# Two attention layers: tile-by-tile norm placement, and fillers and early value steps between the waits for the first layer's copies

**Profiler page.** How to read it: one execution, slowest core, us unless ns; L and a number is a source line. 1 busy time by engine, 2 the same in 40 slices (tenths; PEclk the granted TensorE clock), 3 DMA queues, 4 the chain that set the end, 5 groups by cost and what they waited for, 6 DMA issues and landing times.

```text
span 125.5 us, 2857 instructions; the slowest of 8 cores (121.4 to 125.5 us)
## 1 busy us (share of the span) xinstructions
PE 110.7 (88%) x1121; PEld 90.9 (72%) x1121; DVE 56.1 (45%) x156; ACT 65.0 (52%) x160; POOL 39.8 (32%) x77
## 2 busy tenths in 40 slices
PE   0489999967979989999999999897989999989981
PEld 0357778856767778899777767775759889878970
DVE  4562248958550347104345777643116401243422
ACT  5885546195858371446186266847736341060430
POOL 5867858940000029029159990000003000000000
PEclk9999999999999999999999999589999999999999
DMA  3839735465999995000025673000000000000001
GB/s 93 167 107 216 245 115 186 137 194 84 83 303 305 272 358 234 5 0 3 0 60 186 195 214 77 0 0 0 5 0 0 0 5 0 0 3 0 5 0 63
DMA packets 6960, 12.30 MB, mean 98 GB/s; under 512 B 1529, under 2 KB 4949, under 8 KB 6947
## 3 DMA queue, kind: packets, MB, share of 16 engines
q1 hardware_dynamic: 5123, 8.46, 23.0%
q0 software_dynamic: 1392, 2.68, 7.2%
q10 hardware_dynamic: 432, 0.98, 4.9%
HBM read 7.27 MB, written 0.20 MB: 59 GB/s over the span
## 4 chain that ended last, share of the span: by engine, by line
PE 70%; DMA 9%; POOL 8%; ACT 5%; issue 2%; DVE 2%; SPq 1%
PE bank L953 9%; PE bank L886 7%; PE bank L968 7%; PE bank L961 6%; PE bank L903 6%; PE bank L791 5%; POOL k_aug L266 4%; PE bank L1055 3%; DMA q_aug<-st_r 3%; PE bank L1047 3%; PE bank L859 3%; DMA k_aug<-pick 3%; PE bank L824 3%; DMA tables<-in_tables 3%; POOL q_aug L266 3%; PE bank L942 3%
## 5 line engine op out<-in xcount | busy, mean ns | idle before, releaser
L485 DVE TENSOR_REDUCE neg_max<-bank 98x2 f32<-98x392 f32 (+1 forms) x36 | 20.9, 605 | 8.9 <-PE bank L859 5.7
L369 POOL TENSOR_TENSOR rstd<-veps,half_pow 128x1 f32<-128x1 f32 x8 | 4.4, 555 | 40.5 <-DVE veps L433 40.1
L968 PE MATMUL bank<-tables 128*128 128x256 bf16 x79 | 12.1, 298 | 4.7 <-DMA tables<-in_tables 4.7
L664 ACT ACTIVATE PT<-bank 98x392 f32<-98x392 f32 (+1 forms) x30 | 14.1, 512 | 3.3 <-PE bank L886 3.0
L886 PE MATMUL bank<-q_aug,k_aug 127*98 127x196 f32 (+1 forms) x96 | 14.8, 274 | 0.1
L886 PEld LDWEIGHTS bank<-q_aug,k_aug 127*98 127x98 f32 (+1 forms) x96 | 12.2, 185 | 1.2 <-ACT PT L664 0.6
L968 PEld LDWEIGHTS bank<-tables 128*128 128x128 bf16 x79 | 8.3, 105 | 6.4 <-issue 4.7
L859 PE MATMUL bank<-k_aug,q_aug 127*98 127x196 f32 x48 | 10.2, 296 | 2.0 <-DMA k_aug<-pick 1.1
L953 PE MATMUL bank<-yT,w_up 128*128 128x256 f32 (+1 forms) x48 | 10.9, 381 | 0.1
L953 PEld LDWEIGHTS bank<-yT,w_up 128*128 128x128 f32 (+1 forms) x48 | 8.9, 189 | 1.8 <-DVE yT L500 0.6
L655 ACT ACTIVATE q_aug<-bank 4x784 fp32r<-4x784 f32 (+1 forms) x12 | 7.0, 583 | 6.1 <-PE bank L868 6.0
(11 more groups left out here) (106 smaller groups left out, 187.7 us busy)
## 6 DMA issues: line engine op xcount, KB each, us to landing
w_up<-in_w_up SPq DMA_DIRECT2D x2, 768.0 KB, 10.0
k_aug<-st POOLq DMA_DIRECT2D x18, 64.0 KB, 2.4
w_mix<-in_w_mix SPq DMA_DIRECT2D x1, 900.0 KB, 14.7
q_aug<-st SPq DMA_DIRECT2D x12, 64.0 KB, 2.7
q_aug<-st POOLq DMA_DIRECT2D x12, 64.0 KB, 2.3
q_aug<-st_r SPq DMA_DIRECT2D x12, 56.0 KB
q_aug<-st_r POOLq DMA_DIRECT2D x12, 56.0 KB, 2.3
w_rel<-in_w_rel SPq DMA_DIRECT2D x2, 324.0 KB, 5.6
```

What stands on the lines that cost most here:

```text
L485: v.tensor_reduce(dst, src.rearrange("p (r m) -> p r m", r=2), AX.X, ALU.max, negate=True).then_inc(S["max"], 1)
L664: s.activation(PT[0:rows, p % PT_SLOTS, 0:m], bank[P2_BANK[p % 3]][0:rows, 0:m], ACT.Exp).then_inc(S["exp"], 1)
L968: t_.matmul(bank[b][row:128, 0:2 * 128], ident_16[:, row:128], ident_16[:, :], start=True, stop=True)
```

**Old kernel.**

| what | value |
|---|---|
| time, median of 2 runs | 131.11 us (128.06 and 134.17) |
| the profiled execution: its own time, span of its slowest core (6) | 127.38 us, 125.5 us |
| spans of cores 0 to 7 | 123.1, 123.7, 124.8, 121.9, 121.4, 122.4, 125.5, 122.1 us |
| granted clock of cores 0, 1, 2, 6 | 0.986 |
| granted clock of cores 3, 4, 5, 7 | 1.000 |
| core 1, 22 to 26 us: granted clock | 0.57 |
| core 2, 22 to 26 us: granted clock | 0.70 |
| core 6, 22 to 26 us, and 79 to 84 us: granted clock | 1.00, 0.66 |
| core 4, 22 to 26 us, and 79 to 84 us: granted clock | 1.00, 1.00 |
| busy on core 6: PE, DVE, ACT, POOL | 88%, 45%, 52%, 32% |
| chain that ended last, by engine | PE 70%, DMA 9%, POOL 8%, ACT 5%, DVE 2% |

**Computes.**

```python
def attention_layer(x):                       # twice, with different weights and EPS
    h = layernorm(x) * n1_w + n1_b
    win = window_partition(h, 14)             # zero padded after the norm
    q, k, v = heads(win @ qkv_w + qkv_b)
    attn = (q * HD ** -0.5) @ k.T + rel_h(q) + rel_w(q)
    out = softmax(attn) @ v
    x = x + window_unpartition(out @ proj_w + proj_b)
    h2 = layernorm(x) * n2_w + n2_b
    return x + gelu(h2 @ lin1_w + lin1_b) @ lin2_w + lin2_b
x = attention_layer(x, L0)
x = attention_layer(x, L1)
x = fourier_mix(x, L2)
x = fourier_mix(x, L3)
```

**Patch.** Norms: TensorE transposes tile by tile into two pairs of banks, with a signal for each transpose, and VectorE and ScalarE place each tile with an instruction of 128 columns. In the second layer VectorE norms tile 0 right behind the moments of tile 0, ahead of the statistics of tile 1. The fillers around the transposes change from 10, 4 to 6, 2, 3 (norm 1, first layer), from 17, 6 to 0, 14, 3 (norm 1, second layer) and from 5, 4, 6 to 3, 3, 3 (norm 2, both layers). In the first layer, four of the six value steps move ahead of the attention loop; behind them TensorE waits for the first quad's key and query copies of SyncE's queue, then of GpSimd's, then for the bias copies of SyncE's queue, with 3 fillers behind each wait.

```diff
 OUT_BANK = (2, 3)
-TURN_BANK = (4, 5)
+TURN_BANK = (((0, 1), (4, 5)), ((4, 5), (0, 1)))
 DOWN_BANK = (6, 7)
...
 LEAD = 2
+EARLY = 4
 NEG_SLOTS = 6
 PT_SLOTS = 10
-FILL = ((10, 17), (4, 6), 2, 0, (5, 4), (6, 6), 0, 0, (8, 4))
+FILL = (((6, 2), (0, 14)), (3, 3), 2, 0, (3, 3), (3, 3), 0, 0, (8, 4))
 PAD_SOURCE = 8
...
 
-        PER = dict(stats1=2, stats2=2, aggr1=2, aggr2=2, veps1=2, veps2=2, rstd1=2, rstd2=2, xn1=2, xn2=2, xT_mm=2, xT_dve=1, xT_act=1,
+        PER = dict(stats1=2, stats2=2, aggr1=2, aggr2=2, veps1=2, veps2=2, rstd1=2, rstd2=2, xn1=2, xn2=2, xT_mm=4, xT_dve=2, xT_act=2,
                    a_mm=3, qk_full=3, q_nat=2, qk_hi=3, qk_lo=3, scaled=2, pad_scaled=1, pad_high=1, pad_signed=1, pad_value=1,
...
                    s_mm=18, max=18, mt_mm=UNITS, neg=UNITS, st_mm=15, exp=15, pv=UNITS, o_copy=3,
-                   z_mm=3, inv_sum=3, o_tok=3, oT_mm=3, oT=3, proj=2, x1=2, x2=2, x2_mm=2, x2_dve=1, x2_act=1,
+                   z_mm=3, inv_sum=3, o_tok=3, oT_mm=3, oT=3, proj=2, x1=2, x2=2, x2_mm=4, x2_dve=2, x2_act=2,
                    up=MC, gelu=MC, down=2,
...
 
-            def norm(l, k):
-
-                for t in range(TILES):
-                    need(dve, f"rstd{k}", l, t + 1)
-                    if k == 2:
-                        need(dve, "x1", l, t + 1)
-                    elif l:
-                        need(dve, "x2", l - 1, t + 1)
-                    v.tensor_scalar(xn[:, k - 1, t, :], x[:, t, :], moments[:, k - 1, t, 0:1], rstd[:, k - 1, t:t + 1],
-                                    ALU.subtract, ALU.mult).then_inc(S[f"xn{k}"], 1)
+            def norm(l, k, t):
+
+                need(dve, f"rstd{k}", l, t + 1)
+                if k == 2:
+                    need(dve, "x1", l, t + 1)
+                elif l:
+                    need(dve, "x2", l - 1, t + 1)
+                v.tensor_scalar(xn[:, k - 1, t, :], x[:, t, :], moments[:, k - 1, t, 0:1], rstd[:, k - 1, t:t + 1],
+                                ALU.subtract, ALU.mult).then_inc(S[f"xn{k}"], 1)
 
...
             def place_x(l):
-                need(dve, "xT_mm", l, 1)
                 dve.wait_ge(ld_norm, 16)
-                v.tensor_scalar(xT[:, 0, 0:TOK], bank[0][:, 0:TOK], affine[:, l, 0, 0:1], affine[:, l, 1, 0:1], ALU.mult, ALU.add)\
-                    .then_inc(S["xT_dve"], 1)
+                for t in range(TILES):
+                    need(dve, "xT_mm", l, 2 * t + 1)
+                    v.tensor_scalar(xT[:, 0, 128 * t:128 * t + 128], bank[TURN_BANK[0][t][0]][:, 0:128], affine[:, l, 0, 0:1],
+                                    affine[:, l, 1, 0:1], ALU.mult, ALU.add).then_inc(S["xT_dve"], 1)
 
...
             def place_y(l):
-                need(dve, "x2_mm", l, 1)
-                v.tensor_scalar(yT[:, 0, :], bank[TURN_BANK[0]][:, 0:TOK], affine[:, l, 2, 0:1], affine[:, l, 3, 0:1], ALU.mult, ALU.add)\
-                    .then_inc(S["x2_dve"], 1)
+                for t in range(TILES):
+                    need(dve, "x2_mm", l, 2 * t + 1)
+                    v.tensor_scalar(yT[:, 0, 128 * t:128 * t + 128], bank[TURN_BANK[1][t][0]][:, 0:128], affine[:, l, 2, 0:1],
+                                    affine[:, l, 3, 0:1], ALU.mult, ALU.add).then_inc(S["x2_dve"], 1)
 
...
                         tile_moments(0, 1, t)
-                norm(l, 1)
+                if l == 0:
+                    norm(0, 1, 0)
+                norm(l, 1, 1)
                 if l == 0:
...
                     tile_moments(l, 2, t)
-                norm(l, 2)
+                for t in range(TILES):
+                    norm(l, 2, t)
                 place_y(l)
...
                         tile_moments(l + 1, 1, t)
+                        if t == 0:
+                            norm(l + 1, 1, 0)
                 else:
...
             def place_x(l):
-                need(act, "xT_mm", l, 2)
                 act.wait_ge(ld_norm, 16)
-                s.activation(xT[0:KR, 1, 0:TOK], bank[1][0:KR, 0:TOK], ACT.Identity, bias=affine[0:KR, l, 1, 1:2],
-                             scale=affine[0:KR, l, 0, 1:2]).then_inc(S["xT_act"], 1)
+                for t in range(TILES):
+                    need(act, "xT_mm", l, 2 * t + 2)
+                    s.activation(xT[0:KR, 1, 128 * t:128 * t + 128], bank[TURN_BANK[0][t][1]][0:KR, 0:128], ACT.Identity,
+                                 bias=affine[0:KR, l, 1, 1:2], scale=affine[0:KR, l, 0, 1:2]).then_inc(S["xT_act"], 1)
 
...
             def place_y(l):
-                need(act, "x2_mm", l, 2)
-                s.activation(yT[0:KR, 1, :], bank[TURN_BANK[1]][0:KR, 0:TOK], ACT.Identity, bias=affine[0:KR, l, 3, 1:2],
-                             scale=affine[0:KR, l, 2, 1:2]).then_inc(S["x2_act"], 1)
+                for t in range(TILES):
+                    need(act, "x2_mm", l, 2 * t + 2)
+                    s.activation(yT[0:KR, 1, 128 * t:128 * t + 128], bank[TURN_BANK[1][t][1]][0:KR, 0:128], ACT.Identity,
+                                 bias=affine[0:KR, l, 3, 1:2], scale=affine[0:KR, l, 2, 1:2]).then_inc(S["x2_act"], 1)
 
...
 
-            def transposes(l, k, banks, ready, done):
-                for t in range(TILES):
-                    need(pe, ready, l, t + 1)
-                    for g, (c0, rows) in enumerate(((0, KD), (KD, KR))):
-                        last = t_.transpose(bank[banks[g]][0:rows, 128 * t:128 * t + 128], xn[:, k, t, c0:c0 + rows], ident[:, :])
-                        if t == TILES - 1:
-                            last.then_inc(S[done], 1)
+            def transposes(l, k, t, ready, done):
+                need(pe, ready, l, t + 1)
+                for g, (c0, rows) in enumerate(((0, KD), (KD, KR))):
+                    t_.transpose(bank[TURN_BANK[k][t][g]][0:rows, 0:128], xn[:, k, t, c0:c0 + rows], ident[:, :]).then_inc(S[done], 1)
 
...
                 if n == 0:
-                    need(pe, "xT_dve", l, 1)
-                    need(pe, "xT_act", l, 1)
+                    need(pe, "xT_dve", l, 2)
+                    need(pe, "xT_act", l, 2)
                     need(pe, "scaled", l, 2)
...
                 if f == 0:
-                    need(pe, "x2_dve", l, 1)
-                    need(pe, "x2_act", l, 1)
+                    need(pe, "x2_dve", l, 2)
+                    need(pe, "x2_act", l, 2)
                     pe.wait_ge(ld_up[l], 16)
...
             for l in range(LAYERS):
-                keep_warm(3, FILL[0][l])
-                transposes(l, 0, (0, 1), "xn1", "xT_mm")
-                keep_warm(7, FILL[1][l])
+                for t in range(TILES):
+                    keep_warm(3, FILL[0][l][t])
+                    transposes(l, 0, t, "xn1", "xT_mm")
+                keep_warm(3, FILL[1][l])
                 project(l, 0)
...
                 keep_warm(5, FILL[8][l])
+                if l == 0:
+                    for step in range(EARLY):
+                        value_step(0, step)
+                    for way in ("sp", "pool"):
+                        pe.wait_ge(qk_in[way][0], 16 * sum(c[0] != "r" and c[2] == 0 for c in COPIES[way]))
+                        keep_warm(5, 3)
+                    pe.wait_ge(r_in["sp"][0], 16 * sum(c[0:2] == ("r", 0) for c in COPIES["sp"]))
+                    keep_warm(5, 3)
                 for i in range(UNITS + LEAD + 3):
...
                         if i < 2 and t < P1_TILES[i]:
-                            value_step(l, P1_TILES[0] * i + t)
+                            if l or P1_TILES[0] * i + t >= EARLY:
+                                value_step(l, P1_TILES[0] * i + t)
                         elif i < LEAD:
...
                     residual_before_down(l, t)
-                keep_warm(0, FILL[4][1])
-                transposes(l, 1, TURN_BANK, "xn2", "x2_mm")
-                keep_warm(0, FILL[5][l])
+                for t in range(TILES):
+                    transposes(l, 1, t, "xn2", "x2_mm")
+                    keep_warm(3, (FILL[4][1], FILL[5][l])[t])
                 for f in range(MC):
```

**Effect.** The changed kernel took 130.4 us (median of 11 runs, 129.6 to 138.33), the kernel before 128.08 (median of 10, 126.02 to 134.17). The median of the nine undisturbed executions is 130.24 us. The profiled execution took 133.09 us; its slowest core (7) had the granted clock at 0.50 from about 29 to 50 us, so the other seven cores are read here.

The account below looks back on a forecast made before the run. TensorE was busy 88% of the span, but the data's own path was taken to count where the change acts. Terms 0.9 - 0.6 + 0.2 + 0.8 gave +1.3 (-0.5 with first-layer dip); from 128.06, forecast 128.8 us, range 126.4 to 131.0.

Parts of the forecast that it names:

- slower by over 2%: Whole kernel: outcome given a chance of 0.20, beside 0.70 for within 2% and 0.10 for faster by over 2%.
- the first layer's norm with its fillers: First layer, norm 1: two ScalarE placements replace one, about +0.2 us; no term for the fillers.
- the block ahead of the attention loop: First layer, core 4: value steps and fillers start scores about 1.5 us later, partly hidden by second quad's picks; +0.5 to +1.1.
- the second norm: Norm 2, both layers: smaller last placement and tile 1's transposes no longer queuing save about 0.3 us each, -0.6 in all.
- a dip of its granted clock at 79 to 84 us: Slowest core before: claimed to be one with the second layer's clock dip, which the change leaves.
- The saving: First layer, cores 1 and 2: new work fills the long wait, saving about 1 us if the clock stays at full.
- The second layer's norm: Second layer, first norm: VectorE takes tile 1's statistics 1.4 us later, behind tile 0's norm; net loss 0.9 us.
- The sum: All terms: +1.3 us for a core without a dip, -0.5 for one with the first layer's dip.

**Why the prediction was wrong.**

The forecast was 128.8 us, 0.7 above the run it started from, with within 2% the likeliest. The time of 130.4 us lies in its range, but the change cost 2.7% by the ratio (1.9 to 3.4), several times what was forecast; slower by over 2% had been given a chance of 0.2. The step that failed is the first layer's norm with its fillers: the forecast counted 0.2 us for a second placement and put the fillers (matmuls whose results nobody reads) that the change takes away there at nothing. Two terms of the sum were mis-sized as well, the block ahead of the attention loop and the second norm.

**The main cause, which the forecast did not have, is TensorE's clock level in the first layer, and what the change makes a core pay that is at the lower one.** Here a core is at half rate when its eight first projection matmuls take 3.75 us (1.2 GHz) and at full rate when they take 1.97 (2.4 GHz) or little more. On a core at full rate the second placement cost 0.2 us as forecast: on core 4 the projection began at 9.33 instead of 9.15 us. But the change also cut the fillers around those transposes from 14 to 11, and TensorE's idle time ahead of the projection went from 0.46 to 1.28 us on that core. In the profiles four of eight cores then ran the projections and bias products at half rate, one of eight before. With three fillers ahead of the projection 16 of 24 profiled cores did so, with eight fillers 1 of 24. Adding those five fillers alone took the undisturbed executions from a median of 130.24 us to 127.39, where the kernel before stood at 127.41, and the ratio from 1.027 to 0.993. The metric is the slowest of eight cores, so what strikes any one of them counts in nearly every execution.

Three limits and a misreading belong to this. Idle time and number of fillers changed together; core 1 of the kernel before was idle for 1.42 us there and still ran the projection in 1.97, so the idle time alone does not decide. With the four fillers taken out of the kernel before, four of eight cores were at half rate, and yet the ratio was 1.007 with an interval from 0.997 to 1.018: more cores at half rate alone were not shown to cost anything there. And the kernel before had late cores in many executions already (40 of 87 spans at full granted clock were 123.2 us or more, against 121.4 to 122.4 for its full-rate cores). So the loss is not half rate by itself: the transposed scores of the half-rate cores began at 27.77 to 29.32 us in the changed kernel, at 26.65 on the one in the kernel before. The forecast also misread that core. Core 6, the slowest before, was put down to a dip of its granted clock at 79 to 84 us; it was already 2.7 us behind core 4 at the transposed scores (26.65 against 23.96), through half rate, which the granted clock of 1.00 did not show.

The Trainium skill, "TensorE: Matmul & The Clock Gate", section "What's actually happening", says that the slow clock is the default, that activity releases it, and that the monitor's window runs freely, so that the transition depends on where in it the first matmul lands. The trace agrees that a core starts slow: on core 4 of the kernel before the first ten fillers took 2.29 us, and 17 at 55.52 us took 2.02. It also shows a transition that differs from core to core, 1.97 and 3.75 us for the same eight matmuls of one program in one execution, begun at 9.33 and 9.40 us; where each core stood in such a window no run here shows.

**The block ahead of the attention loop (four value steps, three waits for copies, nine fillers): near on undisturbed cores, too low on cores at half rate.** Forecast was +0.5 to +1.1 us for a core whose copies land early, and about 1 saved on cores that wait long and lose clock through it. On core 4, at full rate, scores began 1.17 us later counted from the projection, 0.39 of it was recovered before the transposed scores, so +0.8. The saving has its mechanism right: the dip between 20 and 28 us, in which the granted clock averaged 0.79, struck 6 of 32 profiled cores without the block and none of 32 with it, and with the block alone taken out of the changed kernel the two full-rate cores, both with that dip, began their transposed scores at 26.41 and 27.05 us instead of a median of 25.11. But the saving did not reach the slowest cores. Cores 1 and 2, which had the dip in the kernel before, went through the projections at half rate in the changed one, and their transposed scores began at 28.15 and 27.77 us instead of 26.09 and 27.00. Without the block, half-rate cores began them at a median of 26.86 us instead of 28.42. A core at half rate comes late, finds its copies landed, and pays for four value steps and nine fillers (2.2 us, from 22.65 to the scores at 24.86 on core 6) with nothing to hide them; 0.2 to 0.6 come back behind it. Taking the block out alone brought the undisturbed executions to 129.42 us, 0.8 less, and the ratio to 1.006. On cores at full rate and without a dip the block cost 0.3 us in the medians of the two kernels with eight fillers (25.01 against 24.71).

**The second layer's norm: the size was near, the reason was incomplete.** The forecast was +0.9 us, because VectorE would take tile 1's statistics late. It cost 1.13 us on every core. But with VectorE's order undone alone it stayed at 4.25 us, since TensorE had been given 14 fillers, 1.53 us, between the transposes of tile 0 and those of tile 1; tile 1 was ready at 58.67 us and its transposes ran at 60.01. With both undone (and eight fillers in the first layer) the stretch took 3.02 us. The two hold-ups are nearly equal: in the changed kernel tile 1's norm ended at 59.77 us on core 4, and the fillers let its transposes begin at 59.90. That the late statistics alone would cost nearly as much follows from these times; a run with the fillers moved and VectorE's order kept was not made. The forecast added up one engine's order and did not walk through TensorE's, so that its size came close is partly luck.

**Norm 2: mis-sized.** Forecast was -0.6 us for both layers together. From the first transposed scores to up in the first layer, core 4 took 22.36 us instead of 22.39, and in the second layer 22.33 instead of 22.39. A placement of 128 columns takes 0.41 us against 0.54 for 256, so half the columns save 0.13 and not half of 0.54. That is all that shows behind the norm of tile 1: from its start to the first matmul of up core 4 took 1.47 us (45.81 to 47.28) instead of 1.59 (44.76 to 46.35). The 0.3 us per layer for transposes that no longer queue is not there.

**The sum.** For a full-rate core the forecast was +1.3 us; core 4 was 2.06 later at the second layer's projection (60.88 against 58.82): 0.18 for the start of the projection, 0.78 for the block, -0.03 for norm 2 and 1.13 for the second layer's norm. The four half-rate cores were 2.2 to 3.65 later there than the one half-rate core before (63.80 to 65.25 against 61.60). On core 6, the latest, 2.67 of it was there at the first transposed scores: 0.2 from the start, 0.8 because the lower level lasted longer on it, and 1.6 net from the block.

With neither half rate nor block, two undisturbed executions took 128.48 and 128.82 us, no better than with the block. The profile names what set the time there: four of eight cores took 23.7 to 23.9 us from the transposed scores to up, where the rest took 22.3. Exactly these four had a granted clock of 0.79 over 28 to 36 us, the rest 1.00:

```profile
28.00:36.00 8.00, 7.19 (x73) 5.72 (x73) 4.10 (x7) 4.32 (x9) 0.00 (x0) 0.79 0.76 194
```

```profile
28.00:36.00 8.00, 6.42 (x78) 5.23 (x78) 4.78 (x10) 5.44 (x11) 0.00 (x0) 1.00 0.80 256
```

These are its cores 0 and 1. With the block and eight fillers one of eight cores had this dip, and with the second layer's norm and its 14 fillers moved as well three of eight. Whether the block or the fillers matter to it stays open; one profile of each is too few.

**What to carry to other kernels.**

Count the idle time and the fillers ahead of the first real matmuls as one item: on this kernel five fillers in 1.3 us of idle time there took back 2.9 us, as much as the whole change had cost. The granted clock read 1.00 all the while; compare the duration of one known matmul across all cores instead. Fillers between two steps of a chain belong to the chain: when the order of the work changes, ask what the next useful instruction of that engine waits for, and place them ahead of a wait that is sure to be longer. A block meant for a wait is free only on the cores that still wait when they come to it. And with a metric of the slowest of eight cores, list for each core which of the late events it had; the event that looks like the cause on the slowest core may be the second of two.

**What the runs showed of the hardware.**

One program on eight cores in one execution ran the same projection matmuls at 0.25 us each (1.97 / 8) on some cores and 0.47 (3.75 / 8) on others, with a granted clock of 1.00 in the records of both. In the kernel before with a longer gap, two cores ran the first part of the projection at full rate (eight matmuls in 2.33 and 2.39 us) and then took 1.72 us for the next 64 bias products, which take 1.12 at full rate: the level fell again within a busy stretch that followed 1.7 us of idle time. A dip of the granted clock to a mean of 0.79 over 8 us, in the first layer's attention, made the way from transposed scores to up 1.3 to 1.6 us longer (23.7 to 23.9 against 22.3). VectorE needed 0.41 us for a 128x128 placement from PSUM and 0.54 for a 128x256 one; ScalarE 0.46 and 0.56 for 64 partitions.
